# One kernel, two stages: fewer sequences ahead of the first pass, a search that starts a pass later with six steps, and the first mix read from PSUM

### What does this kernel compute?

```python
xn = _layernorm(x)
# attention branch, for each of the 8 sequences
h = _ln(xn, ln1_g, ln1_b)
xm = _mix(h, att_time_mix, att_combined_mix)      # neighbours in time mixed in
k, v, r = exp(minimum(xm @ Wk.T, 60)), xm @ Wv.T, xm @ Wr.T
h = h + sigmoid(r) * _wkv(time_decay, time_first, k, v) @ Wo.T   # y = (a + eu*k*v) / (b + eu*k), two scans
h = _ln(h, ln2_g, ln2_b)
xm = _mix(h, ffn_time_mix, ffn_combined_mix)
h = h + sigmoid(xm @ Fr.T) * (square(relu(xm @ Fk.T)) @ Fv.T)
# routed branch
logits = rms_normed(xn) @ router_weight.T + router_bias
_, idx = top_k(logits.T, 256)                     # per expert
out = x + h + weighted_experts(xn[idx])
```

### What does the change do?

Ahead of the first pass only sequences 0 to 3 are normed, transposed and given logits. Sequences 4 to 7 are normed and routed inside the first pass: TensorE transposes them and makes their logits behind the sixth to eighth part of the hidden layer, and VectorE does their normalising between its steps of the scans. Statistics are taken in smaller groups (1, 1, 2, 2 and 2 sequences). The search starts one pass later and has six steps in each of five passes. The first mix reads the transposed sequence 0 straight from PSUM on ScalarE and VectorE. The low halves of Fk are taken on VectorE, not on GpSimd. In the passes the sixth low half of the hidden layer comes before the rounding of the attention output, and two of the steps for the quotient change places. Logits are staged in the tile of the search, and the normed sequences 4 and 6 in the output buffer.

```diff
-BATCHES = (0, 1, 4, 8)
+BATCHES = (0, 1, 2, 4, 6, 8)
 MAG_BITS = 31
-TOTALS = (1, 3, 4, 6)
+TOTALS = (1, 3, 4, 5, 7)
 INPUTS = (1, 3, 4, 5)
-STEPS = 5
-DVE_PASS = 28
+LATER_INPUTS = (0, 1, 2, 3)
+STEPS = 6
+DVE_PASS = 30
...
+        zst = [zst[0], zst[1], zst[0], zst[1], obuf, zst[1], obuf, zst[1]]
...
         def passes(eng, chain, body):
 
+            body(1, 1)
             chain.begin()
-            with eng.Fori(0, (NSEQ - 2) // 2) as j:
+            with eng.Fori(0, (NSEQ - 4) // 2) as j:
                 for k in range(2):
                     chain.round(2 * j + k)
-                    body(1 + 2 * j + k, (1 + k) % 2)
-            chain.round(NSEQ - 2)
-            body(NSEQ - 1, (NSEQ - 1) % 2)
+                    body(2 + 2 * j + k, k)
+            for b in range(NSEQ - 2, NSEQ):
+                chain.round(b - 2)
+                body(b, b % 2)
+
+        def second(b):
+            return isinstance(b, int) and b == 1
 
         def pairs(eng, chain, n, body):
 
...
+            power1(1)
             xm1_low(0)
-            for g in range(1, 3):
-                power1(g)
-                power2(g)
-            pool.wait_ge(scales_used, 1)
-            for i in range(4):
-                c, o = i // 2, slice(i % 2 * H // 2, (i % 2 + 1) * H // 2)
-                low(wfk_l[:, c, o], raw_fk[:, c, o], wfk_h[:, c, o], fk_high, i + 1, fk_low)
+            power2(1)
+            power1(2)
+            power2(2)
             y_low(0)
             xm1_low(1)
             rstd2(0)
             xm2_low(0)
 
             def one(b, k):
+                if second(b):
+                    power1(3)
+                    power2(3)
+                    power1(4)
+                    power2(4)
...
+            normalise(3)
+            channels(2)
+            logits(1)
+            table_of_exp()
+            xm1_high(1)
+            channels(3)
             fk_highs(2)
             fk_highs(3)
-            for b in range(2, 6):
-                if b + 1 < 6:
-                    normalise(b + 1)
-                channels(b)
-                logits(b - 2)
-                if b == 2:
-                    seed(0)
-                    table_of_exp()
-            xm1_high(1)
+            norm2_z(0)
+            keys(1)
+            norm2_x(0)
+            logits(2)
+            logits(3)
             act.wait_ge(fv_in, 16)
             for i in range(2):
                 f = slice(i * HF // 2, (i + 1) * HF // 2)
                 A.activation(wfv_h[:, f, :], raw_fv[:, f, :], ACT.Copy, scale=0.5).then_inc(fv_high, 1)
-            act.wait_ge(z_ready, 7)
-            normalise(7)
-            channels(6)
-            logits(4)
-            channels(7)
-            logits(5)
-            norm2(0, None)
             xm2_high(0)
-            keys(1)
-            logits(NSEQ - 2)
-            logits(NSEQ - 1)
             receptance(1)
-            for k in range(2):
-                act.wait_ge(lg_stored[k], 8 * NSEQ)
 
             def one(b, k):
                 more = not last_of(b, NSEQ)
+                inputs = LATER_INPUTS if second(b) else INPUTS
 
                 def between(f):
-                    if f == 2:
+                    if f == (4 if second(b) else 2):
                         seed(b)
-                    if more and f in INPUTS:
-                        if f == INPUTS[0]:
+                    if more and f in inputs:
+                        if f == inputs[0]:
                             act.wait_ge(xm2_ready, CC * b)
-                        mix_in(b + 1, 1 - k, INPUTS.index(f))
+                        mix_in(b + 1, 1 - k, inputs.index(f))
+                    if second(b) and f == 6:
+                        channels(4)
                     if f == HF - 1:
                         table_of_exp()
 
                 ffn(b - 1, between)
+                if second(b):
+                    channels(5)
+                    logits(4)
+                    channels(6)
+                    logits(5)
+                    channels(7)
+                    logits(6)
+                    logits(7)
+                    for i in range(2):
+                        act.wait_ge(lg_stored[i], 8 * NSEQ)
                 if more:
...
+                    if first_of(b) and f % 4 == 0:
+                        pe.wait_ge(fk_low, 2 + f // 2)
                     if f >= 2:
                         pe.wait_ge(relu_done, b * HF + f - 1)
                     elif search and f == 0:
                         pe.wait_ge(clamp_ready, b + 2)
-                    elif search:
-                        pe.wait_ge(total_read, 2 * b + 1)
+                    elif search and not first_of(b):
+                        pe.wait_ge(total_read, 2 * b - 1)
                     for c in range(CC):
                         o = slice(f * P, (f + 1) * P)
                         last = product3(K_[:, f % 2, :], wfk_h[:, c, o], wfk_l[:, c, o], xm2_h[:, c, :], xm2_l[:, c, :],
                                         start=(c == 0), stop=(c == CC - 1))
                     last.then_inc(fk_done, 1)
+                    if first_of(b) and f == 2:
+                        pe.wait_ge(fv_low, 2)
+                        pe.wait_ge(hl_ready, 1)
                     if f >= 2:
                         hidden_out(b, f - 2)
-                    if not search:
+                    if first_of(b):
+                        if f == 5:
+                            stage_a(4)
+                        elif f == 6:
+                            logits(4)
+                            stage_a(5)
+                        elif f == 7:
+                            logits(5)
+                            stage_a(6)
+                            logits(6)
+                            stage_a(7)
+                            logits(7)
+                    elif not search:
                         if f == 4:
                             tail_ids()
                             tail_permute(0)
...
@@ -1027,39 +1071,35 @@
             stage_a(0)
             pe.wait_ge(proj_low, 1)
             key(0)
+            pe.wait_ge(proj_low, 2)
+            value(0)
+            stage_a(1)
             pe.wait_ge(proj_low, 3)
-            value(0)
             receptance(0)
-            pe.wait_ge(clamp_ready, 1)
-            stage_a(1)
             pe.wait_ge(th_ready, 1)
             pe.wait_ge(rwn_ready, 1)
-            for b in range(2, 6):
-                stage_a(b)
-                logits(b - 2)
+            logits(0)
+            stage_a(2)
+            logits(1)
             pe.wait_ge(proj_low, 5)
             attention_out(0, 0)
-            for b in range(6, NSEQ):
-                stage_a(b)
-                logits(b - 2)
+            stage_a(3)
+            pe.wait_ge(zT_ready, 4)
+            key(1)
+            logits(2)
             z2_channels(0)
-            pe.wait_ge(zT_ready, NSEQ)
-            key(1)
-            logits(NSEQ - 2)
-            logits(NSEQ - 1)
             value(1)
-            pe.wait_ge(lg_ready, NSEQ)
+            logits(3)
+            pe.wait_ge(lg_ready, 4)
             receptance(1)
-            pe.wait_ge(clamp_ready, 2)
-            pe.wait_ge(cnt_ready, 1)
-            total(K_[:, 1, 0:1]).then_inc(total_done, 1)
-            pe.wait_ge(fk_low, 4)
-            pe.wait_ge(fv_low, 2)
 
             def one(b, k):
                 more = not last_of(b, NSEQ)
                 ffn(b - 1, True)
-                pe.wait_ge(total_read, 2 * b)
+                if second(b):
...
-            def wkv(b, search):
-                tail = last_of(b, NSEQ)
+            def wkv(b):
+                tail, front = last_of(b, NSEQ), first_of(b) or second(b)
+                low = (lambda f: None) if first_of(b) else lambda f: hidden_low(b - 1, f)
                 dve.wait_ge(v_done, b + 1)
                 ch.link(V.tensor_tensor(kv, ek, O_[:, :, :], ALU.mult))
-                if search:
+                if not front:
                     count()
                 for c in range(CC):
                     scan(ap, c, kv)
-                if search:
-                    hidden_low(b - 1, 0)
-                else:
-                    second_variance(2)
+                low(0)
+                if front:
+                    second_variance(3 if second(b) else 2)
                 for c in range(CC):
                     ins = V.scalar_tensor_tensor(den[:, c, :], ek[:, c, :], first[:, c:c + 1], bp[:, c, 0:T], ALU.mult, ALU.add)
                 ins.then_inc(den_ready, 1)
-                if search:
+                if not front:
                     decide(b, 0)
-                    if tail:
-                        hidden_low(b - 1, 1)
-                        threshold()
-                    else:
-                        count()
-                        hidden_low(b - 1, 1)
+                if tail:
+                    low(1)
+                    threshold()
+                elif not front:
+                    count()
+                    low(1)
```

(217 more changed lines are left out.)

12 lines of the change are left out of this document (6 added, 6 removed).

### What does the profiler show before the change?

One profiled execution on the slowest core, in us unless ns is written; L12 is line 12 of the kernel. 1 busy time (PEld: TensorE's weight loads), 2 busy tenths in 40 slices (PEclk: granted clock), 3 DMA queues, 4 the chain that ended last, 5 costly groups with the idle time before them and its releaser, 6 DMA issues.

```text
span 645.9 us, 10480 instructions
## 1 busy us (share of the span) xinstructions
PE 571.4 (88%) x3426; PEld 483.9 (75%) x3426; DVE 532.4 (82%) x914; ACT 413.6 (64%) x666; POOL 215.3 (33%) x159
## 2 busy tenths in 40 slices
PE   1647799898998998999989996899999999999991
PEld 0422567776877877877778774568999999999991
DVE  5788449899898898998997999957888898898860
ACT  3297739568678495695685744625777777777650
POOL 1436210321221303203213112041566656656443
PEclk9977899999999999999999997999999999999997
DMA  7542210010000100100101002528568878878612
GB/s 268 190 164 71 71 53 2 1 66 1 33 32 0 65 0 0 65 0 0 65 0 49 17 1 70 191 48 335 171 196 259 232 201 266 220 200 284 202 25 32
DMA packets 36277, 66.97 MB, mean 104 GB/s; under 512 B 7456, under 2 KB 30240, under 8 KB 31776
## 3 DMA queue, kind: packets, MB, share of 16 engines
q1 hardware_dynamic: 29856, 57.79, 26.3%
q0 software_dynamic: 6144, 8.65, 7.3%
q10 hardware_dynamic: 256, 0.26, 0.2%
HBM read 53.59 MB, written 13.11 MB: 103 GB/s over the span
## 4 chain that ended last, share of the span: by engine, by line
PE 44%; DVE 30%; issue 10%; ACT 8%; DMA 3%; POOL 2%; DVEq 1%; SPq 1%; ACTq 0%; POOLq 0%
PE pair L275 9%; PE pair L277 9%; PE pair L276 9%; DVE rounded L1268 5%; DVE arena L1275 5%; PE pair L847 2%; PE pair L894 2%; DVE arena L1295 1%; ACT arena L570 1%; DVE cand L1253 1%; DVE arena L1319 1%; DVE arena L1335 1%; DMA arena<-in_w_proj 1%; DVE arena L1325 1%; DVE arena L1285 1%
## 5 line engine op out<-in xcount | busy, mean ns | idle before, releaser
L275 PE MATMUL pair<-rounded 128*128 128x256 f32 (+1 forms) x640 | 200.9, 314 | 0.2 <-DVE rounded L1529 0.2
L277 PE MATMUL pair<-rounded 128*128 128x256 f32 (+1 forms) x640 | 195.4, 305 | 0.0
L276 PE MATMUL pair<-rounded 128*128 128x256 f32 (+1 forms) x640 | 195.2, 305 | 0.0
L461 POOL TENSOR_TENSOR rounded<-arena,rounded 128x512 fp32r<-128x512 f32 (+1 forms) x44 | 73.2, 1680 | 269.2 <-DVE rounded L1336 158.7
L275 PEld LDWEIGHTS pair<-rounded 128*128 128x128 f32 x640 | 122.6, 191 | 5.4 <-issue 1.4
L277 PEld LDWEIGHTS pair<-rounded 128*128 128x128 f32 x640 | 122.4, 191 | 5.5
L276 PEld LDWEIGHTS pair<-rounded 128*128 128x128 f32 x640 | 122.6, 192 | 5.0 <-issue 1.0
L777 ACT ACTIVATE arena<-pair,arena 128x256 f32<-128x256 f32 x128 | 53.6, 471 | 51.3 <-PE pair L277 51.3
L528 POOL DMA_INDIRECT y<-arena,idx_s x30 | 63.5, 2116 | 16.6 <-POOL idx_s L524 12.1
L860 PE MATMUL pair<-rounded 128*128 128x512 f32 x128 | 54.9, 429 | 11.1 <-ACT rounded L610 10.6
L861 PE MATMUL pair<-rounded 128*128 128x512 f32 x128 | 52.7, 412 | 0.0
(11 more groups left out here) (211 smaller groups left out, 1165.2 us busy)
## 6 DMA issues: line engine op xcount, KB each, us to landing
zT<-in_fc SPq DMA_DIRECT2D x32, 1024.0 KB, 7.5
zT<-in_x SPq DMA_DIRECT2D x16, 256.0 KB, 4.3
token_rows<-arena SPq DMA_DIRECT2D x8, 512.0 KB, 3.1
y<-arena SPq DMA_DIRECT2D x8, 512.0 KB, 2.9
arena<-in_x SPq DMA_DIRECT2D x7, 512.0 KB, 3.4
arena<-in_fc_b SPq DMA_DIRECT2D x16, 128.0 KB, 4.7
arena<-in_w_proj SPq DMA_DIRECT2D x1, 1280.0 KB, 8.0
arena<-in_w_fk SPq DMA_DIRECT2D x1, 1024.0 KB, 6.5
```

The costliest lines, as they stand in the source:

```text
L275: nc.tensor.matmul(o, wh, xh, start=start, stop=False)
L276: nc.tensor.matmul(o, wh, xl, start=False, stop=False)
L277: return nc.tensor.matmul(o, wl, xh, start=False, stop=stop)
L461: G.tensor_tensor(lo, v, hi.bitcast(F32), ALU.subtract).then_inc(done, 1)
```

### What were the times without the change?

| what | value |
|---|---|
| time, median of 3 runs | 648.45 us (647.11 to 648.62) |
| time of the profiled execution | 647.76 us |
| its span, first to last instruction | 645.9 us |
| mean granted TensorE clock | 0.972 |
| TensorE matmuls (PE) busy | 571.4 us, 88% |
| VectorE (DVE) busy | 532.4 us, 82% |
| ScalarE (ACT) busy | 413.6 us, 64% |
| GpSimd (POOL) busy | 215.3 us, 33% |
| chain that ended last, by engine | PE 44%, DVE 30%, issue 10%, ACT 8%, DMA 3% |

### What did the forecast say?

The kernel was taken as bound, where the change acts, by a chain of waits, not one busy engine. Front -24 us, first pass +14 us and five later passes -0.4 us each gave -12 us: 636.5 us, between 626 and 650 us.

### What happened to the run time?

New time over old: 1.0257, so slower.

The kernel after takes 663.94 us (median of 4 runs, 662.54 to 668.5) against 648.26 us: a ratio of 1.0257 (95% interval 1.0204 to 1.0311). It is slower by 15.7 us. The profiled execution took 662.86 us, its span 661.1 us, 15.2 us more than before.

The account below looks back on a forecast made before the run.

Parts of the forecast that it names:

- Later passes: Five later passes, 43.85 us each: earlier sixth low half against sixth step's VectorE load, bounded by TensorE idle: -0.4 us each.
- the gain from the earlier low half: Later passes: sixth low half, 2.22 us on the chain, comes ahead of the rounding; bounded by TensorE's 1.7 us idle.
- The first pass: First pass: 11.6 us of transposes and logits return on almost full TensorE, plus a little for waits: +14 us.
- little for the waits: First pass: small unsized addition for waits between transposes, ScalarE's copies and logits, within the +14 us.
- The front: Before first pass: PSUM mix and single-sequence statistics some 12 us, moved transposes, logits and their wait another 12: -24 us.
- The strongest way to the other side: First pass +22 us from held-back low halves, five passes +1.5 us each, front only 12 us: about 666 us; slower 0.11.
- TensorE was nearly full in the passes: In the passes: TensorE is close to full, 38.32 of 40 us.

### Why was the prediction wrong?

The forecast was 636.5 us, 12 us less than before; measured were 663.94 us, 15.7 us more. The main cause is one wait that the forecast did not have. In the changed kernel the fifth of six search steps puts its total into the PSUM pair that the attention output is to be written to, and VectorE reads it only after the mix of the next sequence, 25.1 us after the start of a pass. TensorE stood idle there for 2.2 to 2.4 us in three passes of five; in the other two it came later itself, at a mean granted clock of 0.96, and waited 0.8 us, and the pass was as long. With the totals in another PSUM pair the kernel took 651.92 us, 12.0 us less.

A second wait, 1.8 us at the fourth total, asked for before VectorE had counted, came to count once the first was gone. With that total one part later as well, the kernel took 647.4 us, level with the kernel before (ratio 0.9985, 0.9973 to 0.9998). What this won was mostly clock, not idle time: at a granted clock of 1.00 a pass took 43.72 us with this wait and 43.57 to 43.90 us without it, but with it three passes of five ran at 0.96 and took 45.4 us. The low clock began right behind the wait; why the same wait was followed by no fall in the other two passes is not shown.

- **Later passes, said to be 0.4 us shorter each.** This step failed by most. They were 2.8 us longer each, 13.8 us in five. The forecast set the gain from the earlier low half against VectorE's load from the sixth step without a price for that load, and bounded only the gain, by TensorE's idle time before. It did not ask what the new decision's place in VectorE's order releases. The gain was there: the reordering alone, put into the kernel before, brought it to 640.44 us, 1.16 us in each pass. Passes with the sixth step as placed were 3.6 us over that (46.3 against 42.66 us). With both waits taken away the later passes were 0.45 us shorter each than before (216.8 against 219.1 us in five), near the size that was forecast.
- **The first pass, said to be 14 us longer.** It was 20.7 us longer. The transposes and logits, put at 11.6 us, took 13.5 us, 1.7 us of it because one group of logits took 3.57 us in place of 1.89 us. TensorE's busy time rose by only 10.0 us (51.72 against 41.76 us), since it had begun the hidden layer at 71.67 us, 3.7 us ahead of VectorE's product that marks the pass. The term that failed is the "little for the waits": TensorE's idle time grew by 10.8 us. The logits waited 7.2 us for ScalarE's four copies out of PSUM, and low halves held up the hidden layer's output for 5.2 us: 1.5 us by the view of waits, and 3.7 us that end 0.1 us behind VectorE's first low half. A pass had 1.9 us of waits before. The logits of a sequence wait for the copy of its transposes, and the next transposes stand behind these logits; the second copy stood behind three activations and a table load. With that copy ahead of them the first pass fell by 4.6 us and the kernel from 647.4 to 643.25 us.
- **The front, said to be 24 us shorter.** It was 19.9 us shorter. Up to the attention output the chain came 14.75 us earlier, more than the 12 us forecast; behind it only 5.1 us were won, where 12 were forecast. In the new front VectorE takes the statistics of sequences 4 and 5 right ahead of the first pass's product, 3.8 us from 71.58 to 75.36 us, and ahead of the low halves of a weight it stood idle for 2.9 us, until 64.94 us, for ScalarE's rounding of it. No run took either away, so how much each cost is not shown.
- **The strongest way to the other side** was put at 666 us, near the time, but by other terms: 12 us from the front (19.9 came), 22 us in the first pass through low halves held back (20.7 us came, with 5.2 us of such waits and 7.2 us for ScalarE's copies), and 1.5 us in each later pass from the sixth step's work (2.8 us came, most of it from the place of its decision). That the sum agreed is luck; the mechanism of the loss did not.

That TensorE was nearly full in the passes was right. That does not make every wait cost its length: the wait at the fourth total cost next to nothing in a pass that kept its clock.

### What carries over to other kernels?

A new step in an engine's order is priced by what waits for it, not by its own time: look up who writes next to the place it reads, above all a PSUM pair that two products share. Moving work into a stage whose engine is nearly full brings the hand-overs between engines with it: here front and first pass together came out 0.85 us longer, and 7.2 us went to waits for copies between transposes and logits. Undo one part at a time: here a gain of 1.1% in the order of two operations was hidden under a loss three times as large (3.6 against 1.16 us in each pass).

### What did the runs show of the hardware?

- The granted clock fell behind some idle stretches of TensorE. With the fourth total moved alone, 4.57 us of waiting were followed by 2 us at 0.50, the lower of its two levels (1.2 of 2.4 GHz), and 2 us at a mean of 0.57; eight transposes took 1.97 in place of 1.09 us. In the changed kernel a wait of 1.8 us was followed by 0.57 from 158 to 162 us in one pass and by no fall in the next. With the totals in another PSUM pair, a pass with the 1.8 us wait took 45.35 us at a mean granted clock of 0.96 and 43.72 us at 1.00. The Trainium skill, "TensorE: Matmul & The Clock Gate", section "What's actually happening", calls the throttled state the default, from which activity releases the engine; the trace agrees, with 0.50 behind the wait of 4.57 us and 1.00 again once TensorE was at work (220 to 222 us).
- VectorE's low half of 128x512 took 2.21 us while GpSimd worked on the attention output, and 0.69 us when it ended before that. The Trainium skill, "SBUF — State Buffer", section "SBUF: two separate sides", says that a VectorE operation with two inputs in SBUF and a GpSimd operation that reads SBUF share a port pair, which the one that starts first holds for its whole instruction, so that the other blocks; the trace agrees, since in the kernel before GpSimd's operation ran from 202.34 to 204.71 us and the low half, begun at 203.05 us, ended at 205.26 us, 0.55 us behind it. A count, with one large input, took 0.75 us beside GpSimd as without it (207.02 us in the changed kernel, where GpSimd worked from 206.47 to 208.85 us).
